# Twelve of sixteen heads' exponentials on ScalarE straight from PSUM, with a new order of all steps

### What is the reference?

```python
x = x + _L0_xattn_ref(_layernorm(x), ctx, ctx, mask, Wq, bq, Wk, bk, Wv, bv, Wo, bo)
x = x + _L0_ffn_ref(_layernorm(x), ...)     # 4-head attention over the batches, norm, mixture of 8 experts, norm
x = x + _L1_xattn_ref(_layernorm(x), ctx, ctx, Wq, Wk)     # 16 heads, the 32 largest of 77 scores kept
x = x + _L1_ffn_ref(_layernorm(x), W_r, W_k, W_v, mu_r, mu_k)

# in _L0_xattn_ref
scores = einsum('bnlh,bnph->bnlp', qm, km) / sqrt(HEAD_DIM)
scores = where(mask, scores, MASK_FILL)
attn = softmax(scores, axis=-1)
out = einsum('bnlp,bnph->bnlh', attn, vm)
```

### What does the change do?

`expA` now handles twelve heads straight from PSUM (it waits for the second half of the maxima before the ninth), `exp` handles the remaining four, and `subB` subtracts maxima for those four alone. The list `ORDER` is replaced as a whole; the steps are the same apart from the fill steps, of which there were 66 and are 59. The excerpt of the list shows the stretches around `kblk1s@0` and `zstats@3`, a stretch of the middle of the units, and no other line.

```diff
             def expA(u):
                 hold(e, "s_max", 2 * u + 1)
                 hold(e, "t_turned", 3 * (u - 1))
-                for h in range(2 * HG):
+                for h in range(3 * HG):
+                    if h == 2 * HG:
+                        hold(e, "s_max", 2 * u + 2)
                     ins = e.activation(e0[:, u % 2, h * KEYS:(h + 1) * KEYS], scores_ps[:, h // HG, h % HG], ACT.Exp, bias=top0[:, u % 2, h:h + 1])
                 ins.then_inc(s["s_expA"], 1)
...
-                e.activation(e0[:, u % 2, 2 * GW:], s0[:, u % 2, 2 * HG:].rearrange("p h k -> p (h k)"), ACT.Exp).then_inc(s["s_exp"], 1)
+                e.activation(e0[:, u % 2, 3 * GW:], s0[:, u % 2, 3 * HG:].rearrange("p h k -> p (h k)"), ACT.Exp).then_inc(s["s_exp"], 1)
...
             def subB(u):
                 hold(e, "s_max", 2 * u + 2)
                 hold(e, "s_exp", u - 1)
-                e.tensor_tensor(s0[:, u % 2, 8:16].rearrange("p (g i) k -> p g i k", g=2), scores_ps[:, 2:4],
-                                top0[:, u % 2, 8:16].rearrange("p (g i) -> p g i", g=2)[:, :, :, None].broadcast_to([P, 2, HG, KEYS]),
+                e.tensor_tensor(s0[:, u % 2, 3 * HG:], scores_ps[:, 3], top0[:, u % 2, 3 * HG:, None].broadcast_to([P, HG, KEYS]),
                                 ALU.add).then_inc(s["s_subB"], 1)
...
 ORDER = """
...
-subB@4 exp@4 ca@3 tb@3 nm@2 tc@3 cc@3 sc@5 cb@3 mx@10 ta@4 hqT@2 v@3 mx@11 ca@4 expA@5 hstats@3 subB@5 hroot@3 tb@4 tc@4 nm@3 cb@4 sc@6 cc@4
...
-mtb@9 ystats@1 aT@3 w12c@0 mtb@10 wv@11 gsc@0 yroot@1 op@3 mtb@11 zbias@2 xadd@3 kblk1s@0 lg@1 mT@2 ynorm@1 zturn@3 gate@1 proj@2 zTc@3
-gexp@1 wu1@0 res@2 w12c@1 ystats@2 yturn@2 ggt@0 oT@2 zstats@3 yroot@2 lg@2 fillT1@7 gown@1 zroot@3 gate@2 gsc@1 qkva@12 qkvb@13 ynorm@2
...
+v@1 ca@2 kblk1s@0 expA@3 tb@2 nm@1 tc@2 subB@3 wgm@0 cc@2 sc@4 exp@3 cb@2 mx@8 ta@3 wix@0 ca@3 mx@9 wgcc@0 expA@4 tb@3 subB@4 tc@3 v@2 cb@3
+nm@2 sc@5 cc@3 exp@4 mx@10 ta@4 fillM0@4 hstats@3 ca@4 tb@4 expA@5 tc@4 v@3 mx@11 subB@5 cc@4 nm@3 sc@6 cb@4 exp@5 mx@12 ta@5 wixc@0 ot@0
...
+wv@10 oT@1 mtb@9 w12c@1 ot@3 wv@11 mtb@10 aT@3 ystats@1 op@3 yroot@1 mtb@11 xadd@3 zstats@3 b12t@0 mT@2 ynorm@1 zturn@3 proj@2 zTc@3 b12b@0
+lg@1 res@2 zroot@3 ystats@2 yturn@2 ggt@0 oT@2 gate@1 yroot@2 lg@2 ggc@0 fillT1@5 gexp@1 gate@2 ynorm@2 qkva@12 fillT1@6 qkvb@13 qs@12
...
```

More of the change, by code:

```diff
@@ L1422 @@
 BEAT = 3
[L1423 to L1426, removed]
@@ L1427 @@
-exp@2 sc@3 ca@2 xbias@0 mx@6 hturn@2 v@1 mx@7 hT@2 expA@3 subB@3 tb@2 nm@1 wixc@0 tc@2 exp@3 sc@4 mx@8 cc@2 hq@2 cb@2 mx@9 expA@4 ta@3 v@2
-subB@4 exp@4 ca@3 tb@3 nm@2 tc@3 cc@3 sc@5 cb@3 mx@10 ta@4 hqT@2 v@3 mx@11 ca@4 expA@5 hstats@3 subB@5 hroot@3 tb@4 tc@4 nm@3 cb@4 sc@6 cc@4
-mx@12 exp@5 ot@0 ta@5 mx@13 v@4 ca@5 aT@0 expA@6 op@0 nm@4 subB@6 tb@5 tc@5 xadd@0 cb@5 sc@7 cc@5 mx@14 exp@6 zturn@0 ta@6 mx@15 zTc@0 v@5
-ca@6 subB@7 expA@7 zstats@0 tb@6 nm@5 zroot@0 tc@6 cb@6 sc@8 cc@6 exp@7 qkva@0 znormp@0 qkvb@1 qs@0 ta@7 qs@1 qkva@2 ca@7 mx@16 qkvb@3 qs@2
@@ L1431 @@
[L1431 to L1438, removed]
@@ L1439 @@
-wv@7 qkva@8 cb@14 subB@15 qkvb@9 zbias@1 qs@8 exp@15 tc@14 yturn@0 qs@9 cc@14 qkva@10 total@7 ystats@0 oT@0 ta@15 tb@15 ca@15 qs@10 qkvb@11
-yroot@0 cb@15 tc@15 znorm@2 qs@11 lg@0 qk@8 mturn@1 gate@0 v@14 qk@9 red@8 red@9 qk@10 wm1@0 ynorm@0 red@10 nm@14 wm2@0 wt@1 qk@11 cc@15
-mT@1 red@11 proj@1 wt@2 soft@2 v@15 res@1 mexp@2 softw@2 wv@8 yturn@1 nm@15 mta@8 oT@1 wv@9 gexp@0 wu0@0 wv@10 b12t@0 ot@3 b12b@0 gown@0
-mtb@9 ystats@1 aT@3 w12c@0 mtb@10 wv@11 gsc@0 yroot@1 op@3 mtb@11 zbias@2 xadd@3 kblk1s@0 lg@1 mT@2 ynorm@1 zturn@3 gate@1 proj@2 zTc@3
@@ L1443 @@
-gexp@1 wu1@0 res@2 w12c@1 ystats@2 yturn@2 ggt@0 oT@2 zstats@3 yroot@2 lg@2 fillT1@7 gown@1 zroot@3 gate@2 gsc@1 qkva@12 qkvb@13 ynorm@2
-qs@12 qs@13 qkva@14 ggc@0 qkvb@15 qs@14 znorm@3 qs@15 gt@0 ggt@1 seen0@0 qk@12 gTc@0 gmm@0 qk@13 red@12 qk@14 red@13 gt@1 ux@0 gTc@1 ggc@1
-qk@15 fillM0@8 fillT1@9 red@14 gexp@2 gmm@1 zbias@3 red@15 soft@3 uroot@0 gown@2 mexp@3 softw@3 xown@0 gt@2 gTc@2 x2p@0 wv@12 gsc@2 wv@13
-fillT1@10 fillM1@11 fillT1@12 fillM1@13 fillT1@14 mta@12 mtb@13 wv@14 wv@15 mtb@14 ux@1 mtb@15 x2s@0 mT@3 vroot@0 proj@3 uroot@1 ggt@2 res@3
@@ L1447 @@
[L1447 to L1458, removed]
@@ L1459 @@
-acts@1 sq@1 down@1 end@1""".split()
+ORDER = """hstats@0 maskf@0 hroot@0 cen@0 wqx@0 hnormd@0 hnorm@0 masks@0 wqxc@0 k0m@0 fillT1@0 k0c@0 hturn@0 vm@0 kfill@0 kstand@0 hT@0 hq@0 vkeep@0
+hqT@0 kblk@0 hstats@1 sc@0 vs0@0 mx@0 hroot@1 vs1@0 mx@1 expA@0 vmask@0 vs2@0 hnormp@1 vmask@1 k1m@0 kblk@1 hturn@1 subB@0 vmask@2 exp@0
+sc@1 k1c@0 hT@1 mx@2 ta@0 tb@0 ca@0 mx@3 expA@1 tc@0 kblk@2 fillM0@1 fillM0@2 hq@1 hstats@2 fillM0@3 subB@1 hroot@2 kblk@3 cc@0 sc@2 cb@0
+exp@1 xbias@0 mx@4 ta@1 hqT@1 v@0 wmix@0 ca@1 hnormp@2 expA@2 mx@5 tb@1 subB@2 tc@1 nm@0 cb@1 sc@3 cc@1 exp@2 mx@6 hturn@2 ta@2 hT@2 mx@7
@@ new lines @@
+v@1 ca@2 kblk1s@0 expA@3 tb@2 nm@1 tc@2 subB@3 wgm@0 cc@2 sc@4 exp@3 cb@2 mx@8 ta@3 wix@0 ca@3 mx@9 wgcc@0 expA@4 tb@3 subB@4 tc@3 v@2 cb@3
+nm@2 sc@5 cc@3 exp@4 mx@10 ta@4 fillM0@4 hstats@3 ca@4 tb@4 expA@5 tc@4 v@3 mx@11 subB@5 cc@4 nm@3 sc@6 cb@4 exp@5 mx@12 ta@5 wixc@0 ot@0
+mx@13 ca@5 v@4 aT@0 subB@6 expA@6 tb@5 nm@4 op@0 tc@5 xadd@0 cc@5 sc@7 cb@5 zstats@0 ta@6 exp@6 zturn@0 ca@6 v@5 mx@14 zTc@0 zroot@0 mx@15
+expA@7 hroot@3 tb@6 nm@5 hq@2 subB@7 qkva@0 hqT@2 tc@6 qs@0 cc@6 sc@8 cb@6 mx@16 ta@7 exp@7 qkvb@1 mx@17 expA@8 qkva@2 qs@1 tb@7 qs@2 qkvb@3
@@ new lines @@
+subB@8 v@6 qs@3 ca@7 qk@0 cb@7 hnormp@3 tc@7 nm@6 cc@7 sc@9 mx@18 v@7 xbias@1 red@0 expA@9 mx@19 qk@1 ta@8 nm@7 qk@2 subB@9 ot@1 exp@8 aT@1
+sc@10 mx@20 exp@9 tb@8 ca@8 red@1 op@1 cb@8 red@2 qk@3 tc@8 hturn@3 mx@21 cc@8 wm0@0 hT@3 znormp@0 red@3 expA@10 soft@0 subB@10 zbias@0 ta@9
+xbias@2 tb@9 ca@9 sc@11 mexp@0 wt@0 softw@0 xown@0 cb@9 tc@9 v@8 mx@22 cc@9 xadd@1 expA@11 wv@0 ta@10 nm@8 total@0 zturn@1 mx@23 v@9
+zstats@1 ca@10 wv@1 zroot@1 exp@10 hq@3 zTc@1 subB@11 nm@9 total@1 tb@10 wv@2 hqT@3 tc@10 qkva@4 cc@10 wv@3 qkvb@5 qs@4 ta@11 qs@5 ca@11
@@ new lines @@
+sc@12 cb@10 mx@24 qkva@6 exp@11 expA@12 qkvb@7 qs@6 tb@11 qs@7 tc@11 v@10 mx@25 qk@4 subB@12 total@2 cc@11 cb@11 nm@10 sc@13 exp@12 mx@26
+total@3 ta@12 tb@12 mx@27 ca@12 v@11 cb@12 red@4 qk@5 expA@13 qk@6 tc@12 nm@11 subB@13 ot@2 red@5 cc@12 sc@14 aT@2 red@6 qk@7 znorm@1 mx@28
+ta@13 op@2 red@7 ca@13 mturn@0 mx@29 exp@13 v@12 mT@0 soft@1 expA@14 subB@14 xadd@2 zstats@2 proj@0 tb@13 res@0 zroot@2 mexp@1 exp@14 tc@13
+cb@13 softw@1 sc@15 cc@13 zbias@1 nm@12 zturn@2 ta@14 wv@4 v@13 ca@14 wv@5 total@4 zTc@2 mx@30 mx@31 expA@15 total@5 wm1@0 wv@6 nm@13
@@ new lines @@
+total@6 wv@7 ystats@0 qkva@8 wt@1 tb@14 yroot@0 qs@8 tc@14 cb@14 qkvb@9 subB@15 cc@14 qkva@10 total@7 exp@15 qs@9 yturn@0 qs@10 qkvb@11 oT@0
+wm2@0 qs@11 qk@8 ta@15 wt@2 qk@9 red@8 tb@15 lg@0 cb@15 ca@15 qk@10 red@9 wu0@0 mturn@1 gate@0 w12c@0 v@14 qk@11 gexp@0 mT@1 red@10 znorm@2
+xbias@3 red@11 tc@15 nm@14 proj@1 cc@15 ynorm@0 soft@2 gown@0 v@15 mexp@2 softw@2 wv@8 gsc@0 res@1 mta@8 nm@15 zbias@2 wv@9 yturn@1 wu1@0
+wv@10 oT@1 mtb@9 w12c@1 ot@3 wv@11 mtb@10 aT@3 ystats@1 op@3 yroot@1 mtb@11 xadd@3 zstats@3 b12t@0 mT@2 ynorm@1 zturn@3 proj@2 zTc@3 b12b@0
@@ new lines @@
+lg@1 res@2 zroot@3 ystats@2 yturn@2 ggt@0 oT@2 gate@1 yroot@2 lg@2 ggc@0 fillT1@5 gexp@1 gate@2 ynorm@2 qkva@12 fillT1@6 qkvb@13 qs@12
+fillT0@7 qs@13 qkva@14 gown@1 qkvb@15 qs@14 qs@15 gt@0 gTc@0 gsc@1 qk@12 gt@1 gmm@0 qk@13 red@12 qk@14 ggt@1 red@13 gTc@1 ux@0 fillM1@8
+ggc@1 qk@15 red@14 znorm@3 gmm@1 uroot@0 red@15 soft@3 gexp@2 zbias@3 gown@2 mexp@3 gsc@2 softw@3 x2p@0 wv@12 wv@13 fillT1@9 fillM1@10
+fillT1@11 fillM1@12 fillT1@13 mta@12 mtb@13 wv@14 xown@1 wv@15 mtb@14 ux@1 mtb@15 x2s@0 mT@3 seen0@0 vroot@0 proj@3 fillM0@14 res@3 gt@2
@@ new lines @@
+fillT1@15 gTc@2 ystats@3 yturn@3 ggt@2 oT@3 yroot@3 lg@3 ggc@2 uroot@1 gate@3 gmm@2 x2p@1 seen1@0 z2s@0 fillT1@16 fillT0@17 places@0
+fillM1@18 cap@0 pick@0 fillM1@19 lturn@0 fillT0@20 x2s@1 lT@0 fillT0@21 ask@0 ux@2 fillM0@22 vroot@1 q1c@0 fillT1@23 qSa@0 qSb@0 z2s@1
+fillM1@24 keepS@0 fillT1@25 pick@1 keepS@1 tk@0 beat@0 tk@1 less@0 fillT0@26 lturn@1 lT@1 beat@1 xd@0 tk@2 exp1@0 uroot@2 beat@2 tk@3 xown@2
+ask@1 x2p@2 fillT1@27 q1c@1 beat@3 tk@4 fillT1@28 fillT0@29 beat@4 tk@5 qSa@1 keepS@2 beat@5 x2s@2 fillM1@30 tk@6 beat@6 tk@7 beat@7 ge@0
@@ new lines @@
+less@1 fillT0@31 fillM0@32 tk@8 xd@1 exp1@1 beat@8 weigh@0 tk@9 fillT1@33 fillM1@34 beat@9 xp@0 tk@10 vroot@2 beat@10 tk@11 fillM1@35
+beat@11 z2s@2 fillT1@36 tk@12 beat@12 tk@13 pt0@0 fillM1@37 fillT1@38 fillT1@39 tk@14 qSb@1 keepS@3 pick@2 pc@0 tk@15 beat@13 fillT0@40
+beat@14 ge@1 fillT0@41 fillT1@42 tk@16 weigh@1 tk@17 less@2 pt1@0 beat@15 pc@1 tk@18 fillM0@43 xp@1 fillM0@44 fillT1@45 lturn@2 pt2@0 tk@19
+xd@2 pc@2 lT@2 beat@16 beat@17 tk@20 fillM1@46 fillT0@47 fillT0@48 ask@2 tk@21 q1c@2 hspread@0 tk@22 less@3 hS@0 beat@18 hsc@0 exp1@2
@@ new lines @@
+fillT0@49 fillM0@50 beat@19 exp1@3 tk@23 val0@0 htk@0 val1@0 hexp@0 beat@20 fillM1@51 fillT1@52 hweigh@0 fillM1@53 ge@2 hwt@0 fillM1@54
```

(3 more changed lines are left out.)

### What did one profiled run look like?

One profiled execution on the slowest core, in us unless ns is written; L12 is line 12 of the kernel. 1 busy time (PEld: TensorE's weight loads), 2 busy tenths in 40 slices (PEclk: granted clock), 3 DMA queues, 4 the chain that ended last, 5 costly groups with the idle time before them and its releaser, 6 DMA issues.

```text
span 224.8 us, 4295 instructions; the slowest of 8 cores (222.7 to 224.8 us)
## 1 busy us (share of the span) xinstructions
PE 197.0 (88%) x1383; PEld 144.8 (64%) x1383; DVE 180.9 (80%) x730; ACT 109.3 (49%) x332; POOL 97.3 (43%) x138
## 2 busy tenths in 40 slices
PE   7398899999999999999989978888877696799783
PEld 5266587888689877888889965666522232335372
DVE  0649987658777898999867897895899999999953
ACT  2123898988664798787622747243020221331131
POOL 1214041020494173938861556974786325113120
PEclk9969999999999999999999999999999999999998
DMA  5899700000000000000000000000000000000000
GB/s 105 250 379 380 243 15 4 0 0 3 0 0 3 0 6 0 0 4 0 0 3 0 4 1 0 0 3 0 0 1 0 1 3 0 1 0 0 3 1 23
DMA packets 2662, 8.09 MB, mean 36 GB/s; under 512 B 635, under 2 KB 1488, under 8 KB 2384
## 3 DMA queue, kind: packets, MB, share of 16 engines
q1 hardware_dynamic: 2208, 7.19, 8.9%
q10 hardware_dynamic: 432, 0.63, 1.3%
HBM read 7.69 MB, written 0.13 MB: 35 GB/s over the span
## 4 chain that ended last, share of the span: by engine, by line
PE 40%; DVE 35%; POOL 4%; issue 3%; ACT 1%; POOLq 0%; DVEq 0%
PE psM L1196 12%; DVE w1T L962 9%; DVE top L960 8%; PE psT L1184 5%; PE psM L1225 4%; PE psS L1172 3%; PE psT L1239 3%; POOL prod L366 3%; PE psT L1070 3%; PE psM L1133 2%; DVE vals L850 2%; PE psM L1210 2%; PE psM L1246 1%; DVE top L778 1%; PE psM L1332 1%
## 5 line engine op out<-in xcount | busy, mean ns | idle before, releaser
L1196 PE MATMUL psM<-vblk,pT 128*128 128x81 f32 (+1 forms) x320 | 37.9, 272 | 0.0
L1196 PEld LDWEIGHTS psM<-vblk,pT 128*128 128x128 f32 (+1 forms) x320 | 37.1, 192 | 1.0 <-issue 1.0
L528 ACT ACTIVATE e<-psS,top 128x77 f32<-128x77 f32 x128 | 29.4, 349 | 4.9 <-DVE top L778 4.9
L1388 PE MATMUL psT<-warm_in 128*128 128x512 bf16 x84 | 22.9, 381 | 7.1 <-DVE top L960 3.5
L778 DVE TENSOR_REDUCE top<-psS 128x8 f32<-128x616 f32 x32 | 24.6, 792 | 5.3 <-PE psS L1172 5.2
L366 POOL TENSOR_TENSOR prod<-qkv 128x512 f32<-128x512 f32 x16 | 20.3, 1290 | 10.5 <-DVE qkv L819 9.1
L1184 PE MATMUL psT<-early,e 128*128 128x128 f32 (+1 forms) x160 | 23.0, 274 | 1.6 <-DVE vblk L738 1.0
L1184 PEld LDWEIGHTS psT<-early,e 128*128 128x128 f32 (+1 forms) x160 | 18.1, 141 | 7.2 <-issue 5.3
L1388 PEld LDWEIGHTS psT<-warm_in 128*128 128x128 bf16 x84 | 6.6, 97 | 19.5 <-DVE top L960 7.1
L826 DVE TENSOR_REDUCE sc<-prod 128x16 f32<-128x512 f32 x16 | 10.8, 679 | 4.7 <-POOL prod L366 4.7
L960 DVE MAX8 top<-w1T 128x8 f32<-128x77 f32 x96 | 14.5, 223 | 0.0
(11 more groups left out here) (271 smaller groups left out, 433.7 us busy)
## 6 DMA issues: line engine op xcount, KB each, us to landing
w1T<-in_w1T SPq DMA_DIRECT2D x1, 2064.0 KB
w<-in_w SPq DMA_DIRECT2D x1, 2048.0 KB
xs<-in_x SPq DMA_DIRECT2D x3, 256.0 KB, 10.2
weights<-in_weights SPq DMA_DIRECT2D x1, 644.0 KB, 9.6
rows<-in_rows SPq DMA_DIRECT2D x1, 576.0 KB, 11.7
for_values<-in_value ACTq DMA_DIRECT2D x1, 314.5 KB, 10.4
xs<-in_x ACTq DMA_DIRECT2D x1, 256.0 KB, 5.8
consts<-in_consts SPq DMA_DIRECT2D x1, 230.5 KB, 11.0
```

The source lines that it names most:

```text
L528: ins = e.activation(e0[:, u % 2, h * KEYS:(h + 1) * KEYS], scores_ps[:, h // HG, h % HG], ACT.Exp, bias=top0[:, u % 2, h:h + 1])
L1196: ins = mm(pv_thrice[:, :, at:at + VB], pT[0:CHUNK[c], u % 2, c], v[:, None, :].broadcast_to([CHUNK[c], 3, VB]), start=(c == 0), stop=(c = ...
L1388: mm(T0, warm_in[:], warm_in[:, None, :].broadcast_to([P, 4, P]), start=True, stop=True, skip_group_check=True)
```

### How fast was the old version?

| quantity | value |
|---|---|
| time, median of 3 runs | 227.48 us (227.07 to 227.88) |
| the profiled execution's own time | 226.57 us |
| its span on the slowest core (page) | 224.8 us (cores 222.7 to 224.8) |
| TensorE matmul busy | 197.0 us, 88% |
| VectorE busy | 180.9 us, 80% |
| ScalarE busy | 109.3 us, 49% |
| GpSimd busy | 97.3 us, 43% |
| chain that ended last | PE 40%, DVE 35%, POOL 4%, issue 3%, ACT 1% |

### What happened to the run time?

Run time went up by 2.0%.

| | before | after |
|---|---|---|
| time, median | 227.62 us (227.07 to 227.88, 4 runs) | 232.0 us (231.16 to 233.31, 4 runs) |
| ratio to before, with its 95% interval | | 1.0201 (1.0162 to 1.0241) |
| span of the slowest core in the profiled execution | 224.8 us | 230.6 us |

I forecast 226.1 us, with 223.2 to 229.4 as the range. The time lies outside, on the other side.

A forecast was written before the change was run, and what follows sets the result against it. The prediction took TensorE as the limit from 30 to 110 us. It summed 227.5 + 1.0 (early units) - 1.4 (kblk1s moved) - 1.0 (last block's zstats and smaller shifts) = 226.1 us, range 223.2 to 229.4.

The forecast's parts named there:

- The longer expA: Among the units, 30 to 110 us: ScalarE's 9.0 us more not directly on the end-setting path; TensorE has at most 0.8 us idle.
- A loss of 1.0 us in the early units: From 30 to 50 us, about four units: ScalarE rises from 17.51 to 19.7 of 20 us, costing about 1 us.
- The new list was to return 2.4 us behind the units: After the units: kblk1s leaves the chain, -1.4 us; last block's zstats follows xadd at once, with smaller shifts, about -1 us.
- The list's own price in the units: Among the units: the sum held no term for a cost of the new order there.
- The strongest way to the other side: Middle units: ScalarE starves TensorE; half of 9.0 us shows, order returns 2.4, about 229.6 us; slower in all 0.30.
- The amounts of work: In the 16 units: subB falls from 792 to about 400 ns; ScalarE gains 9.0 us in all.

### Why was the prediction wrong?

**The main cause.** Up to the last scores TensorE's stream of matmuls sets the pace, and the change lengthens it by 4.2 us and shortens nothing behind it. On a core with full clock, the first to the last scores take 85.9 us instead of 81.7, the last scores to the last normalization (nm) 23.3 us instead of 23.4, and what follows 100.3 us instead of 100.1. Half of the 4.2 us are waits; the other 2.1 us are steps of TensorE that the new list puts in between, and that are not saved elsewhere. Both halves of the change cost by themselves. The split of twelve and four heads alone, on the old list, took 3.2% longer than the kernel before (interval 2.4 to 4.0%; 210.6 us from the first scores to the last VectorE instruction on a core with full clock, against 205.3). The new list alone, with the old split, took 3.4% longer (2.8 to 3.9%; 210.4 us). Both together took 209.6 us.

**Why the split costs.** The scores of the next unit can start only when expA has read the PSUM banks, so expA lies in a loop: scores, maxima, exponentials, next scores. Twelve heads make expA 2.7 us long instead of 1.8. With the split alone TensorE's scores waited five times for expA, 2.5 us in all, where they had waited 0.2 us in all and not for expA. Under the new list that loop is seldom what TensorE waits for: in the changed kernel the scores wait for expA once, 1.6 us, and there because VectorE is late with the maxima. So the new list leaves the longer expA its room, and pays for it with steps and waits of its own.

**Loop, not load.** The kernel before, with exponentials added to ScalarE behind expA, took 1.0041 times as long (1.0 to 1.0082); 4.7 us more of ScalarE's time cost 0.5 us. With three exponentials a unit added inside expA, 9.4 us more cost 3.0 us, and the scores waited for expA again, 1.4 us on the matmuls' side. So a microsecond of ScalarE costs by where it stands. The split alone lost another 1.2 us up to the last scores. The lengths fit that: it adds four exponentials a unit to expA and not three, and in the seven rounds in which the next scores follow expA's end by about 0.1 us or less in both kernels, its rounds are 0.21 to 0.22 us longer, one exponential's time. What is not isolated is another 1.3 us behind the last scores; one wait of 1.2 us of TensorE for ScalarE's copy of zT is seen there.

**The steps of the prediction, one by one.**

- The longer expA was taken to lie off the path that sets the end, because TensorE has only 0.8 us of idle time to give back from 30 to 110 us. That bound on a gain says nothing of a loss: an engine that is busy 79.2 of 80 us has nothing to give back, but much to lose when its supplier comes later. With the split alone TensorE fell to 74.7 of 80 us.
- A loss of 1.0 us in the early units was the one cost in the sum, from ScalarE's busy share of 19.7 of 20 us. This step failed: the first to the last scores took 4.2 us more, and with the split alone about 4 us more, with ScalarE at 17.9 of 20 and 26.1 of 30 us, never full. The sum to make was that of the loop: how long before the next scores expA ends in the kernel before (0.1 to 0.8 us in eight of 15 rounds), against the 0.84 us that four more heads take.
- The new list was to return 2.4 us behind the units, 1.4 for kblk1s (the kblk row below, VectorE's spreading of the second layer's keys) moved into the units and 1.0 for the statistics of the last block. This step failed too: both moves happened and gave nothing, 100.1 and 100.3 us from the last nm of the units to the end. The rows below show why.
- The list's own price in the units was put at nothing. It is 2.1 us more of TensorE's steps between the first and the last scores, and waits ahead of the scores of units 1 to 3, before 31 us, where the prediction did not look.
- The strongest way to the other side was ScalarE starving TensorE through the middle, at 229.6 us, already outside the range given. The direction was right, the mechanism only in part: ScalarE was nowhere saturated, and the scores of the changed kernel wait for VectorE's maxima and subB.
- The amounts of work were close: subB fell from 792 to 471 ns (400 forecast), ScalarE gained 10.0 us (9.0 forecast).

The place where the 2.4 us were to come from, on core 0 of the kernel before (start, length, engine, line), with GpSimd's zob (a bias addition) between:

```profile
121.62 0.69 DVE L850 TENSOR_TENSOR vals<-qkv,scw 128x512 f32<-128x512 f32 x1 [0.15 <-PE psT L1239]
...
125.67 1.27 POOL L359 TENSOR_TENSOR zob<-zt,rows 128x512 f32<-128x512 f32 x1
125.89 1.38 DVE L719 TENSOR_TENSOR kblk<-k,consts 128x308 f32<-128x308 f32 x1
...
127.19 0.18 DVE L871 TENSOR_TENSOR lgs<-psM,rstd_y 128x32 f32<-128x32 f32 x1
...
131.84 0.38 DVE L764 BATCH_NORM_AGGREGATE mv_z<-stats_z 128x2 f32<-128x6 f32 x4
...
134.19 1.14 DVE L819 SCALAR_TENSOR_TENSOR qkv<-psM,rstd_z,rows 128x384 f32<-128x384 f32 x2
```

and on core 4 of the kernel after, where nm of unit 15 ended 3.3 us later, at 124.14 us:

```profile
32.66 0.47 DVE L721 TENSOR_TENSOR kblk<-k,consts 128x308 f32<-128x308 f32 x1
...
123.80 1.27 POOL L359 TENSOR_TENSOR zob<-zt,rows 128x512 f32<-128x512 f32 x1 [3.31 <-DVE oo L859]
...
124.06 1.56 DVE L851 TENSOR_TENSOR vals<-qkv,scw 128x512 f32<-128x512 f32 x1
...
130.88 0.38 DVE L766 BATCH_NORM_AGGREGATE mv_z<-stats_z 128x2 f32<-128x6 f32 x4
...
133.91 0.16 DVE L872 TENSOR_TENSOR lgs<-psM,rstd_y 128x32 f32<-128x32 f32 x1
...
135.55 0.19 DVE L872 TENSOR_TENSOR lgs<-psM,rstd_y 128x32 f32<-128x32 f32 x1
...
137.43 1.13 DVE L820 SCALAR_TENSOR_TENSOR qkv<-psM,rstd_z,rows 128x384 f32<-128x384 f32 x2
```

The statistics of the last block are ready 4.2 us earlier, counted from the end of nm of unit 15 (7.1 against 11.4 us behind it), and qkv, which needs them, still starts 13.3 us behind it in both. Three things took the room. Only some 0.5 us of kblk's 1.38 us were its own; the rest fell together with zob, and in the changed kernel zob falls together with vals (VectorE's weighted values), which takes 1.56 us instead of 0.69. The eight instructions of the gate of block 1 (lgs is the first of a gate) ran ahead of those statistics before, from 127.19, and now run behind them, from 133.91 to 135.49, right before the gate of block 2 and then qkv. And in these 13.3 us VectorE waits 1.7 us instead of 1.0, while its work falls only from 11.7 to 10.9 us.

**What the list paid elsewhere.** The new list alone, with the old split, keeps expA short and still cost 5.1 us on a core with full clock, so its cost does not come from ScalarE's load. In the changed kernel, between the first and the last scores, the scores wait 1.6 us for the expA that waits for maxima behind wmix (seven VectorE instructions that prepare weights for later blocks) and 1.2 us for subB. With wmix moved away, the core with full clock took 208.4 us instead of 209.6: that wait was worth 1.2 us. The wait of 1.7 us ahead of the last value product, behind the last scores, was worth nothing there: with the normalization of unit 14 moved ahead as well, it fell to 0.55 us and the sum stayed at 208.5 us, because VectorE's chain ends the stretch. That the list's 2.1 us of TensorE steps between the first and the last scores cost as much is read from the traces; no run undid these moves alone.

**The clock.** In the profiled execution of the changed kernel five of the eight cores ran a part of the time between 16 and 130 us at the lower of the two levels, 1.2 instead of 2.4 GHz; in that of the kernel before it was two. The stretch from 16 to 30 us on core 6, the slowest (its length, busy us and instructions of TensorE's matmuls and weight loads, VectorE, ScalarE and GpSimd, then the mean granted clock, 0.63), and on core 4, the fastest:

```profile
16.00:30.00 14.00, 14.00 (x75) 10.36 (x76) 10.45 (x34) 8.99 (x34) 4.91 (x7) 0.63 0.78 286
```

```profile
16.00:30.00 14.00, 10.99 (x87) 8.23 (x85) 12.76 (x36) 11.56 (x46) 5.77 (x7) 1.00 0.79 284
```

Core 6 took 212.6 us from the first scores to the last VectorE instruction, 3.0 us more than core 4. The time is that of the slowest core, so the clock adds to what the order of the work costs; how much of the 4.4 us is its share was not isolated. The kernel with wmix moved, 1.2 us faster on a core with full clock, was measured no faster; in its profiled execution the slowest core had a mean granted clock of 0.69 from 120 to 131 us and took 212.1 us, against 208.4 on the core with full clock. That the clock ate the gain fits these numbers, and no run shows it by itself.

### What carries over to other kernels?

Price a longer instruction by the loop in which it stands, and not by the busy share of its engine: look in the timeline how long before the next round it ends, in each round, and compare that with what it grows by. A bottleneck engine that reads as busy throughout says how little can be gained, never how little can be lost. And before counting a piece taken off a chain as a gain, look at what the next step on that engine waits for besides it.

### What did the runs show of the hardware?

In the kernel before, the kblk instruction of the second layer's keys took 1.38 us while GpSimd's zob, a bias addition, ran from 125.67 to 126.94 us; it ended 0.33 us after zob. Moved into the units, with GpSimd idle, it took 0.47 us. The Trainium skill, "SBUF — State Buffer", section "SBUF: two separate sides", says that a VectorE operation with two SBUF inputs and a GpSimd operation that reads SBUF exclude each other for the whole of an instruction; these rows agree. So 0.9 of the 1.38 us was never kblk's own work, and a row's length there should not be counted as what moving it would free. In the changed kernel zob ran from 123.80 to 125.07 us, and the vals instruction that started beside it, at 124.06, took 1.56 us, where it took 0.69 us in the kernel before, without zob beside it: moving kblk away moved the collision, and did not end it.
